# A written-out issue order of TensorE's units replaced by a rule in proportion to columns, in a causal attention stage

### What does this kernel compute?

```
x = x + attn_a(layernorm(x));  x = x + ffn(layernorm(x))
x = x + attn_b(layernorm(x));  x = x + ffn(layernorm(x))      # x: 4 x 1024 x 128, float32

def attn_b(x, Wq, Wk, Wv, Wo):                                 # 16 heads of 8, 1024 tokens
    Q, K, V = split_heads(x @ Wq.T), split_heads(x @ Wk.T), split_heads(x @ Wv.T)
    Q, K = rope(Q), rope(K)
    logits = where(causal, Q @ K.T / sqrt(8), -inf)
    return merge_heads(softmax(logits) @ V) @ Wo.T
```

### Which lines change?

The written-out list, one string for each piece (e an exponential unit, v a value block, s a score unit), is removed. Instead each exponential unit and value block of a step has a cost, its columns, and score units are placed ahead of it until their columns have reached the same share of their sum as the middle of the item has of the sum of the others. The value block always comes right behind the first exponential unit of the piece, except for score units. The order among the score units, among the exponential units and among the value blocks stays, and so do all waits and the programs of the other engines.

```
-ORDER = ("essesvs", "evsess", "esv", "essv", "esessv", "essvses", "esvsses", "essvsses", "esvse", "essvsse", "esssvs", "essv")
...
+            def score_columns(slot, u):
+                return max_units(slot)[u][1] * len(max_units(slot)[u][2])
+
+            def others(s):
+                at = [("exp", s, u, NPAR * exp_units(s)[u][1] * width(s)) for u in range(len(exp_units(s)))]
+                return at[:1] + [("values", s - PLAG, None, BG * width((s - PLAG) % NPIECE))] + at[1:]
+
+            OTHERS = [item for s in range(NPIECE) for item in others(s)]
+            ALL_SCORES = sum(score_columns(slot, u) for slot in range(NT) for u in range(len(max_units(slot))))
+            ALL_OTHERS = sum(cost for _, _, _, cost in OTHERS)
+
             def step(n, first):
                 scores = [(slot, u) for slot in range(NT) for u in range(len(max_units(slot)))]
-                done = 0
-                for s in range(NPIECE if 0 <= n < NG else 0):
-                    u = 0
-                    for kind in ORDER[s]:
-                        if kind == "e":
-                            exp_unit(n, s, u)
-                            u += 1
-                        elif kind == "v":
-                            if n * NPIECE + s >= PLAG:
-                                value_block(*divmod(n * NPIECE + s - PLAG, NPIECE))
-                        else:
-                            slot, v = scores[done]
...
+                done = columns = passed = 0
+                for kind, s, u, cost in OTHERS if 0 <= n < NG else []:
+                    while done < len(scores) and columns * ALL_OTHERS < (passed + cost / 2) * ALL_SCORES:
+                        slot, v = scores[done]
+                        m = max_group(n, slot)
+                        if m is not None:
+                            begin_maxima(m, slot, v)
+                            max_unit(m, slot, v)
+                        if (slot, v) == (TURN_SLOT, 0) and n + 1 < NG:
+                            turn_unit(n + 1)
+                        columns += score_columns(slot, v)
+                        done += 1
+                    if kind == "exp":
+                        exp_unit(n, s, u)
+                    elif n * NPIECE + s >= 0:
+                        value_block(*divmod(n * NPIECE + s, NPIECE))
+                    passed += cost
```

### What does the profiler show before the change?

One profiled execution on the slowest core, in us unless ns is written; L12 is line 12 of the kernel. 1 busy time (PEld: TensorE's weight loads), 2 busy tenths in 40 slices (PEclk: granted clock), 3 DMA queues, 4 the chain that ended last, 5 costly groups with the idle time before them and its releaser, 6 DMA issues. The chain is left out here.

```text
span 2155.6 us, 45576 instructions
## 1 busy us (share of the span) xinstructions
PE 1992.7 (92%) x16998; PEld 1093.8 (51%) x16998; DVE 1767.5 (82%) x2383; ACT 1367.0 (63%) x3435; POOL 1234.8 (57%) x599
## 2 busy tenths in 40 slices
PE   6686899999999999799999999967999999999997
PEld 2233555655555555345544444334555555555553
DVE  6986798998999997458888888547998998999993
ACT  8455566667666666336776766745667667666663
POOL 0116777777777776435122222257777877777770
PEclk9799999999999999999999999989999999999999
DMA  2003211211111110242322222022211111211111
GB/s 65 0 1 103 59 36 35 46 40 32 44 40 35 40 42 21 61 131 64 93 51 51 52 51 51 15 82 64 49 37 36 44 39 33 45 41 36 36 36 44
DMA packets 85473, 101.38 MB, mean 47 GB/s; under 512 B 13504, under 2 KB 60552, under 8 KB 83208
## 3 DMA queue, kind: packets, MB, share of 16 engines
q1 hardware_dynamic: 82824, 96.77, 18.0%
q10 hardware_dynamic: 2432, 1.70, 0.3%
HBM read 33.94 MB, written 10.49 MB: 21 GB/s over the span
## 5 line engine op out<-in xcount | busy, mean ns | idle before, releaser
L849 POOL TENSOR_TENSOR ffn_RN<-ffn_SS,ffn_mhalf 128x16 f32<-128x16 f32 x128 | 372.5, 2910 | 273.0 <-DVE ffn_SS L795 272.5
L843 POOL TENSOR_TENSOR ffn_QK<-ffn_T 128x1024 f32<-128x1024 f32 x128 | 421.1, 3290 | 21.0 <-DVE ffn_T L743 20.9
L590 ACT ACTIVATE ffn_PB<-ffn_s,ffn_NM 128x128 f32<-128x128 f32 x1024 | 360.6, 391 | 100.8 <-DVE ffn_NM L765 100.8
L1996 DVE TENSOR_REDUCE attn_b_NX<-attn_b_s 128x1 f32<-128x512 f32 (+3 forms) x608 | 365.1, 656 | 67.7 <-PE attn_b_s L1697 65.6
L1914 ACT ACTIVATE attn_b_PT<-attn_b_s 128x1024 f32<-128x1024 f32 (+1 forms) x320 | 284.1, 939 | 124.8 <-PE attn_b_s L1731 124.4
L634 ACT ACTIVATE ffn_SQ<-ffn_w 128x1024 f32<-128x1024 f32 x128 | 131.1, 1024 | 312.0 <-DVE ffn_T L743 311.7
L837 POOL TENSOR_TENSOR ffn_PB<-ffn_PB,ffn_RDEN 128x1024 f32<-128x1024 f32 x128 | 243.7, 1904 | 24.9 <-DVE ffn_RDEN L728 24.9
L379 PE MATMUL ffn_w<-ffn_Wqkv,ffn_H 128*128 128x512 f32 x512 | 248.1, 608 | 9.5 <-ACT ffn_SQ L634 5.1
L590 ACT ACTIVATION_READ_ACCUMULATOR ffn_PB<-ffn_s,ffn_NM 128x1 f32 x1024 | 236.9, 231 | 0.0
L1697 PE MATMUL attn_b_s<-attn_b_KS,attn_b_QS 62*128 62x512 f32 (+3 forms) x768 | 225.0, 405 | 0.1
L759 DVE TENSOR_TENSOR ffn_QK<-ffn_QK,ffn_RN 128x1024 f32<-128x1024 f32 x128 | 218.6, 1708 | 0.4 <-POOL ffn_RN L849 0.3
(11 more groups left out here) (250 smaller groups left out, 3775.6 us busy)
## 6 DMA issues: line engine op xcount, KB each, us to landing
ffn_Voff<-ffn_Vcur SPq DMA_DIRECT2D x248, 128.0 KB, 2.3
ffn_H<-ffn_Y SPq DMA_DIRECT2D x64, 128.0 KB, 2.5
ffn_H<-ffn_U SPq DMA_DIRECT2D x64, 128.0 KB, 2.5
attn_b_QS<-attn_b_qk_parts SPq DMA_DIRECT2D x64, 128.0 KB
attn_b_KS<-attn_b_qk_parts SPq DMA_DIRECT2D x64, 128.0 KB
attn_b_qk_parts<-attn_b_RP SPq DMA_DIRECT2D x6, 1024.0 KB, 9.4
ffn_rope<-in_ffn_rope_dram SPq DMA_DIRECT2D x4, 1024.0 KB, 7.9
attn_b_rope<-attn_b_OS SPq DMA_DIRECT2D x252, 16.0 KB
```

Of the source, the lines that this page charges most:

```text
L590: last = act.activation(PB[:, x % 2, e, p, :], s_ps[:, e, p * P:(p + 1) * P], ACT.Exp, bias=NM[:, x % 2, e, p:p + 1], accum_out=DEN[:, x % ...
L843: pool.tensor_tensor(QK[:, x % 2, :, :, :].rearrange("p c q k -> p (c q k)"), T1[:, :, :, :].rearrange("p c h k -> p (c h k)"), T2[:, :, : ...
L849: pool.tensor_tensor(RN[:, x % 2, :], SS[:, x % 2, :], mhalf[:, :], ALU.pow).then_inc(rnorm, 1)
L1996: dve.tensor_reduce(at, bank, AX_X, ALU.max, negate=True).then_inc(s1_read, 1)
```

### How fast was the old version?

| | before |
|---|---|
| median of 3 runs | 2157.31 us (2149.68 to 2159.57) |
| the profiled execution, its own time | 2157.31 us |
| its span in the trace | 2155.6 us |
| TensorE matmul busy | 1992.7 us (92%) |
| VectorE busy | 1767.5 us (82%) |
| ScalarE busy | 1367.0 us (63%) |
| GpSimd busy | 1234.8 us (57%) |

### What happened to the run time?

The kernel now needs 0.82% more time.

| | before | after |
|---|---|---|
| median of 6 runs | 2155.77 us (2149.35 to 2162.16) | 2174.23 us (2166.73 to 2178.0) |
| ratio | | 1.0082, 95% interval 1.0052 to 1.0112 |
| the profiled execution, its own time | 2157.31 us | 2163.13 us |
| its span in the trace | 2155.6 us | 2161.4 us |
| VectorE busy / ScalarE busy | 1767.5 / 1367.0 us | 1773.1 / 1369.1 us |

The changed kernel is slower, by 18.5 us in the medians (11 to 24 us by the interval). The first view is the page of the changed kernel, the two groups of the stage (busy us, mean ns | idle before); the second is the exponentials' line in the view of the score tiles, which answers to the earlier trace rows.

A forecast was written before the change was run, and what follows sets the result against it. VectorE was taken to nearly set the step, with some 25 us of reductions in 26.4 us. Of up to 1.3 + 0.9 = 2.2 us lacking, 0.9 us x 16 = 15 us on 2157.3 gave 2172 us, between 2150 and 2188.

The forecast's parts named there:

- 2172 us, slower: Whole kernel: predicted 2172 us, between 2150 and 2188, with a chance of 0.58 for slower and 0.29 for the same.
- 0.9 us a step: Step loop of the second attention: the loss taken, somewhat under half of 2.2 us, over 16 steps 15 us.
- ScalarE sets the pace of pieces 0, 1, 4 and 5: Narrow value-block pieces: in-order TensorE waits for ScalarE, which needs 4.3 us in pieces 0 and 1, 4.7 in 4 and 5.
- Five score units for seven starve VectorE: Pieces 0 to 1 and 4 to 5: VectorE gets 3.4 us of work for 4.8, lacking up to 2.2 us a step.
- 4.7 us of ScalarE's work in pieces 4 and 5, 4.3 us in pieces 0 and 1: ScalarE's durations added up: exponentials of 1.02 or 0.81 us plus one output copy of 0.59 us per pair of pieces.
- The 25 us of VectorE's reductions a step: Each step: about 38 reductions at 0.68 us (0.55 for 384 columns), some 25 us of the 26.4 us step.
- The wide pieces 6 to 9 must pay for 18 score units in place of 15: Pieces 6 to 9: score units moved there must be paid there, 18 instead of 15; no separate time was given.
- The other side: Whole step: VectorE fed more evenly, a third of its waits vanish, 0.9 us a step, 2143 us; chance of faster 0.13.

### Why was the prediction right in its time and wrong in its main reason?

TensorE works through a program of three kinds of units in order: score units, which VectorE reduces to maxima, exponential units, which ScalarE turns into exponentials, and value blocks, which multiply earlier exponentials by the values. A step of 12 pieces is one group of four heads; the wide pieces have a pair of exponential units each.

The main cause: in pieces 0 and 4 the rule puts the value block between the two exponential units, where the list has it behind both. ScalarE is the engine without slack there. TensorE then needs 1.24 and 1.35 us from one exponential unit to the next (score unit, value block of 0.64 us, score unit, exponential unit), where ScalarE could start one every 0.92 us. The second exponential starts 0.32 and 0.43 us later, 0.75 us a step, and ScalarE cannot catch up within the dense pieces: the time from piece 0 to piece 4 grew by 0.37 us and that of pieces 4 and 5 by 0.34 us. Shown both ways: with only the value block moved behind the pair the changed kernel's step fell from 27.0 to 26.3 us and its median to 2154.23 us, 0.9977 of the kernel before (0.9954 to 1.0001; some 2 us above it at one granted clock, by estimate); with only that move made the other way the kernel before went from 26.0 to 26.8 us and ran 1.0051 times as long (1.0017 to 1.0084). In the list's order all of that was lost in pieces 4 and 5, as the delay of piece 0 was made up by piece 4, so the price of such a place depends on the order around it. With that value block cut to half its queries, 0.64 to 0.43 us, the two gaps shrank by 0.21 us each and the step by 0.44.

Point by point:

- **2172 us, slower.** 2174.23 us was measured, 18.5 us over the kernel before, and 0.9 us a step had been forecast for 1.0 in the traces. The agreement is luck: the loss in a step came from another cause, the borders of steps gave 4.1 us back, and about 6 of the 18.5 us go, by the estimate read off at one clock, with a lower granted clock of the timed executions. None of the three was in the sum.
- **ScalarE sets the pace of pieces 0, 1, 4 and 5, with a TensorE that works in order.** Right. In the kernel before ScalarE is idle for 0.0 us from the first exponential of piece 0 to that of piece 2, and likewise from piece 4 to piece 6.
- **Five score units for seven starve VectorE by up to 2.2 us a step there.** This step failed, and it was the main one. With the rule's counts kept and only the value block put behind the pair the step was 26.3 us, and pieces 0 and 1 and pieces 4 and 5 took 3.7 and 4.2 us, no more than before. With the list's counts restored and the value block left between the pair it was still 26.8 us. In step 7 VectorE idles only 0.13 and 0.59 us in these two pairs of pieces after the change (0.23 and 0.31 before), so most of its missing units were bridged; that the three score banks do this is argued and was not tried. Only when the pairs of pieces were cut to three score units did VectorE starve: 28.3 us a step. The prediction compared sums over pieces and did not look at the order inside one.
- **4.7 us of ScalarE's work in pieces 4 and 5, 4.3 us in pieces 0 and 1.** Mis-sized. They took 4.2 and 3.8 us in the kernel before, with ScalarE never idle: exponentials of 1.02 us that stand ready start every 0.92 us, so adding durations counts about 0.1 us too much for each. The Trainium skill ("ScalarE: Activation LUTs", section "What ACT_TABLE_LOAD costs") says that back-to-back ACTIVATEs overlap by about 93 ns, and the trace agrees, with 0.10 us. The 25 us of VectorE's reductions a step were added up in the same way: 608 of them are busy for 365.1 us, 22.8 us a step.
- **The wide pieces 6 to 9 must pay for 18 score units in place of 15.** Nearly nothing: they took 11.05 us before and 11.12 after. What is left of the loss once the value block is moved is 0.3 us a step. The trace has it in pieces 9 and 10, which take 5.26 us for 4.75, less what pieces 6 and 7 gain (5.25 us for 5.55). Which place in their order costs it was not tried.
- **The other side, that an evenly spread order feeds VectorE better and saves 0.9 us a step.** It did not: VectorE's wait for scores went from 18.9 to 21.4 us in 180 us.
- **Not foreseen: the rule gives something back at the border of steps.** The first exponential of a step needs rows that are turned by TensorE, copied by VectorE and sent by DMA. In the steps without a wait the copy starts 5.06 us ahead of that exponential in the kernel before and 5.95 us in the changed one. Before, that is too late in a few steps. The two views are the DMA issues and TensorE's instructions of the kernel before at the end of step 12:

```profile
1322.88 2.44 SPq L1567 DMA_DIRECT2D attn_b_QS<-attn_b_MT  x4
```

```profile
1326.32 0.16 PEld L1750 LDWEIGHTS attn_b_o<-attn_b_PT,attn_b_VQ 128*32 128x32 f32 x8
1328.88 0.22 PEld L1731 LDWEIGHTS attn_b_s<-attn_b_QS,attn_b_KS 64*128 64x128 f32 x2 [2.40 <-issue]
1328.91 0.50 PE L1731 MATMUL attn_b_s<-attn_b_QS,attn_b_KS 64*128 64x512 f32 x2 [1.74 <-DMA attn_b_QS<-attn_b_MT]
```

TensorE's weight loads stood 2.40 us ahead of the first exponential unit of the step, and the row of its matmul names the DMA of those rows as what ended its idle time. From the last exponential of a step to the first of the next went 38.1 us over the 15 borders before and 34.0 us after. From 1000 to 1378 us three waits of TensorE end with this DMA in each of the two kernels that have the list's order in pieces 7 to 11 (2.9 us in the kernel before, 2.4 us in the one with the value block put between the pair), and at most one, of 0.4 us, in each of the five that have the rule's order there. The borders took 38.1 and 37.6 us in the two, 31.0 to 34.3 us in the five. That the DMA ends the wait is read from the rows and was not tried alone.

The traces add up so. From the first to the last exponential the loop took 422.5 us before and 431.5 after, 9.0 us more: +13.1 us within the steps and -4.1 us at the borders. The kernel before lost some 2.5 us of its 422.5 in step 13, to a stretch of 6.8 us at half the clock (1.2 of 2.4 GHz) that began at 1329.5 us; the changed one met none there. Without that stretch it is 15.6 us within the steps and 11.5 us for the loop. That is close to the 12.5 us, an estimate, by which the two kernels' whole times differ at one granted clock (0.972: 2158.2 and 2170.7 us, each from a line through the kernel's executions). The rest of the 18.5 us in the medians goes with the clock: the timed executions of the changed kernel had a median of 0.969, and its profiled one, with 0.977, took 2163.13 us and was faster than all six.

### What carries over to other kernels?

When one in-order engine feeds two others, look for the stretch where a consumer has no slack, and compare the feeder's working time between two units for that consumer with the consumer's time for one. Where it is above, the place costs up to the difference: in the changed kernel nearly all of it at both places, in the list's order nothing at one place and more at the other. Here the long unit that neither consumer was waiting for, the value block, did better behind the pair of units that fill both banks than between them; spreading units by their share of columns over a step misses this, as it balances sums. Step lengths from the trace, taken where the clock is full, separate variants that whole times hardly do. They leave out what happens at the borders of steps, so the whole loop is to be compared as well.

### What did the runs show that had not been expected?

ScalarE's exponentials of 1.02 us start every 0.92 us when their banks are ready, and VectorE's reductions likewise overlap: 608 of 0.656 us mean (399 us) are busy for 365.1 us. In the list's order, one value block's place in two of twelve pieces, no work added, is 0.8 us of a 26 us step.
